# Sorting 50,000 graph edges for scatter and gather: two permutations against one ranking over the whole target

**Trace summary.** How to read it: one execution, slowest core, us unless ns; L and a number is a source line. 1 busy time by engine, 2 the same in 40 slices (tenths; PEclk the granted TensorE clock), 3 DMA queues, 4 the chain that set the end, 5 groups by cost and what they waited for, 6 DMA issues and landing times. The chain is left out here.

```text
span 5658.7 us, 73214 instructions
## 1 busy us (share of the span) xinstructions
PE 2963.5 (52%) x21258; PEld 2540.8 (45%) x21266; DVE 2800.5 (49%) x4804; ACT 471.4 (8%) x1155; POOL 3630.1 (64%) x3569
## 2 busy tenths in 40 slices
PE   4656566464645464464546454256662333436664
PEld 3422222254545454464446354136662333436664
DVE  7799899678525862387328742421114111231113
ACT  1630000000210021001110021000000000100001
POOL 3477587367775777577757777037772777447772
PEclk9998778766956686667756685565555565655555
DMA  0000000052114311341125212221112111211111
GB/s 7 0 1 1 1 1 1 17 130 72 54 53 102 97 52 53 77 125 48 53 52 139 60 53 52 52 86 53 53 53 31 53 53 53 31 41 53 53 53 28
DMA packets 159477, 289.91 MB, mean 51 GB/s; under 512 B 64474, under 2 KB 90168, under 8 KB 159058
## 3 DMA queue, kind: packets, MB, share of 16 engines
q0 software_dynamic: 109824, 199.76, 16.9%
q1 hardware_dynamic: 49484, 87.80, 4.4%
HBM read 261.84 MB, written 25.06 MB: 51 GB/s over the span
## 5 line engine op out<-in xcount | busy, mean ns | idle before, releaser
L915 POOL DMA_INDIRECT held<-table,tsrc x1760 | 1746.9, 993 | 698.8 <-issue 534.4
L970 PE MATMUL ps<-rows_of,member 128*125 128x128 f32 x2544 | 854.2, 468 | 675.0 <-DMA rows_of<-table,sdst 332.6
L970 PEld LDWEIGHTS ps<-rows_of,member 128*125 128x125 f32 x2544 | 638.9, 328 | 700.2 <-issue 700.2
L970 PE MATMUL ps<-held,member 128*125 128x128 f32 x3520 | 599.7, 339 | 655.3 <-DVE held L948 490.8
L970 PEld LDWEIGHTS ps<-held,member 128*125 128x125 f32 x3520 | 549.0, 245 | 676.8 <-issue 676.8
L915 POOL DMA_INDIRECT rows_of<-table_rel,skind x416 | 393.3, 945 | 345.8 <-ACTq L1010 219.3
L1254 PE MATMUL ps<-scores_src,y 125*128 125x100 bf16 x5376 | 445.7, 251 | 276.5 <-DVE y L1199 276.5
L942 DVE TENSOR_TENSOR member<-sloc,ps 128x1000 f32<-128x1000 f16 (+1 forms) x108 | 124.8, 1157 | 924.5 <-PE ps L973 463.1
L915 POOL DMA_INDIRECT rows_of<-table,tsrc x440 | 416.0, 945 | 254.6 <-issue 133.8
L948 DVE TENSOR_TENSOR held<-held,ps 128x1024 f32<-128x1024 f32 (+2 forms) x228 | 268.8, 1179 | 626.2 <-DMA held<-table,tsrc 626.2
L457 POOL DMA_INDIRECT by_source<-at_pair,at_row x400 | 475.6, 1189 | 139.9 <-issue 121.2
(11 more groups left out here) (300 smaller groups left out, 3779.9 us busy)
## 6 DMA issues: line engine op xcount, KB each, us to landing
h<-place_list SPq DMA_DIRECT2D x112, 500.0 KB
held<-table,tsrc POOLq DMA_INDIRECT x1760, 2.5
table_rel<-stage SPq DMA_DIRECT2D x50, 250.0 KB
rows_of<-table,tsrc POOLq DMA_INDIRECT x440, 2.5
rows_of<-table_rel,skind POOLq DMA_INDIRECT x416, 2.5
rows_of<-table,sdst POOLq DMA_INDIRECT x416, 2.5
by_source<-at_pair,at_row POOLq DMA_INDIRECT x400, 2.6
table<-h SPq DMA_DIRECT2D x32, 187.5 KB
```

The lines of the kernel that those rows point to most:

```text
L915: nc.gpsimd.indirect_dma_start(rows[n % slots][:, b * D:(b + 1) * D], None, table, bass.IndirectOffsetOnAxis(ap=index[:, i + b:i + b + 1], ...
L970: last = nc.tensor.matmul(k.ps[0:L, bass.ds(to_acc[b], D)], one, rows[n % slots][:, b * D:(b + 1) * D], start=False, stop=False, skip_grou ...
```

**Old kernel.**

| what | value |
|---|---|
| median of 3 runs | 5645.24 us (5640.21 to 5648.77) |
| profiled execution | 5660.3 us, its span 5658.7 us |
| busy in the span | POOL 64%, PE 52%, DVE 49%, ACT 8% |
| first `place` (by source), DVE at work | from 17.42 us |
| `place` by place in the group | from 109.78 us |
| first `permute` (zeroing matmul) | from 334.20 us |
| `place` by group (its second pass of marks and counts) | from 672.47 us |
| second `permute` | from 754.87 us |
| lists stored, sorting ended | 1075.43 us |
| first store of the four layers' tables | 1135.15, 1740.71, 2346.60, 2953.54 us |

**Reference program.**

```python
def gat_conv(x, src, dst, W, a_src, a_dst, bias):
    n = x.shape[0]
    h = (x @ W).reshape(n, H, C)
    alpha_src = jnp.einsum('nhc,hc->nh', h, a_src)
    alpha_dst = jnp.einsum('nhc,hc->nh', h, a_dst)
    e = jax.nn.leaky_relu(alpha_src[src] + alpha_dst[dst], NEG_SLOPE)
    emax = jax.ops.segment_max(e, dst, num_segments=n)
    ex = jnp.exp(e - emax[dst])
    denom = jax.ops.segment_sum(ex, dst, num_segments=n)
    alpha = ex / denom[dst]
    msg = h[src] * alpha[:, :, None]
    return jax.ops.segment_sum(msg, dst, num_segments=n).reshape(n, H * C) + bias
# four of these (with self loops); then
#   relational: row=src, col=dst, weights by edge type, sum over row
#   neighbour mean: target=src, neighbour=dst
#   concatenation: sum of h[src] over dst, divided by the degree
```

**Change tried.** The order by target is found in one ranking. `rank_in_columns` finds, for each column of 125 edges, how many of each node it has and which edges of the same node lie on earlier lanes, 4 columns a turn (a group is told apart by a vector of three numbers beside the place's one-hot). `segment_starts` makes the start of each node's run in each column by scans, `rank_all` picks each edge's position, and a single `permute` moves the sources; 25 more small products set the first lane of each node, with its self loop and a mark, and one sets the groups' ends. The labels of the other lanes are spread from the marks along the sorted rows in `transposed_lists`. Of the 400 scatters, 150 are issued beside `rank_in_columns`, 150 beside `permute`, and 25 at the end of GpSimd's part of each attention layer, from copies of the indices and pairs. The preparation (`group_points`) runs on GpSimd beside the counting of the first `place`.

```diff
--- before.py
+++ after.py
-BESIDE = 26
+QUAD = 4
+QUADS = CE // QUAD
+EARLY = 300
+LATER = (CE - EARLY) // 4
+END = float(L + 1)
...
+            split(k, dve, k.dst[:, :], k.dst_group[:, :], k.dst_place[:, :], CE)
...
+            ch(dve, nc.vector.tensor_copy(k.late_row[:, :], k.row_of[:, EARLY:]))
+            ch(dve, nc.vector.tensor_copy(k.late_pair[:, :, :], k.pair[:, EARLY:, :]))
+def scatter(k, pool, rows, pairs, first, last):
+    for c in range(first, last):
+        k.nc.gpsimd.indirect_dma_start(
+            k.by_source, bass.IndirectOffsetOnAxis(ap=rows[:, c:c + 1], axis=0), pairs[:, c, :],
+            None).then_inc(k.scattered.sem, 16)
+def place(k, parts, cols, digits, width, padded, chunks, group_row, beside):
...
+def rank_in_columns(k):
+        @block.gpsimd
+        def _(pool):
+            scatter(k, pool, k.row_of, k.pair, 0, EARLY // 2)
+        @block.vector
+        def _(dve):
+            def mark(t):
+                c = slice(QUAD * t, QUAD * (t + 1))
+                if t >= 2:
+                    dve.wait_ge(k.turned.sem, k.turned.at(t - 1))
+                nc.vector.tensor_copy(k.at_place[t % 2][:, :, L:], k.point[:, c, :])
+                nc.vector.tensor_tensor(k.at_place[t % 2][:, :, 0:L], col(k.dst_place[:, c], L),
+                                        row(k.count16[0:LP, 0:L], QUAD), ALU.is_equal)
+                nc.vector.tensor_tensor(k.in_group[t % 2][:, :, :], col(k.dst_group[:, c], G),
+                                        row(k.count16[0:LP, 0:G], QUAD), ALU.is_equal).then_inc(k.marks_ready.sem, 1)
+            def take(t):
+                dve.wait_ge(k.turned.sem, k.turned.at(t + 1))
+                nc.vector.tensor_copy(k.met[:, :, QUAD * t:QUAD * (t + 1)],
+                                      counted(t).rearrange("l (c g) -> l g c", g=G)).then_inc(k.taken.sem, 1)
+            mark(0)
+            mark(1)
+            for t in range(QUADS):
+                take(t)
+                if t + 2 < QUADS:
+                    mark(t + 2)
...
+            def lift(t):
+                act.wait_ge(k.turned.sem, k.turned.at(t + 1))
+                nc.scalar.copy(flat(k.place_rows[:, QUAD * t:QUAD * (t + 1), :]), turned(t)).then_inc(k.lifted.sem, 1)
+            def sift(t):
+                act.wait_ge(k.matched.sem, k.matched.at(t + 1))
+                if t >= 2:
+                    act.wait_ge(k.summed.sem, k.summed.at(t - 1))
+                nc.scalar.activation(k.earlier[t % 2][:, :], matched(t), ACT.Relu,
+                                     bias=k.minus[0:LP, :]).then_inc(k.sifted.sem, 1)
...
+            def turn(t):
+                pe.wait_ge(k.marks_ready.sem, k.marks_ready.at(t + 1))
+                if t >= 2:
+                    pe.wait_ge(k.lifted.sem, k.lifted.at(t - 1))
+                    pe.wait_ge(k.taken.sem, k.taken.at(t - 1))
+                for j in range(QUAD):
+                    nc.tensor.matmul(turned(t)[:, LP * j:LP * (j + 1)], k.at_place[t % 2][:, j, :],
+                                     k.ident16[0:LP, 0:LP], start=True, stop=True)
+                    last = nc.tensor.matmul(counted(t)[:, G * j:G * (j + 1)], k.at_place[t % 2][:, j, 0:L],
+                                            k.in_group[t % 2][:, j, :], start=True, stop=True)
+                last.then_inc(k.turned.sem, 1)
+            def match(t):
+                pe.wait_ge(k.lifted.sem, k.lifted.at(t + 1))
+                if t >= 2:
+                    pe.wait_ge(k.sifted.sem, k.sifted.at(t - 1))
+                nc.tensor.matmul(matched(t), k.ident16[0:LP, 0:LP], row(k.late16[0:LP, 0:LP], QUAD), start=True,
+                                 stop=False, skip_group_check=True)
+                for j in range(QUAD):
+                    to = matched(t)[:, LP * j:LP * (j + 1)]
+                    edge = k.place_rows[:, QUAD * t + j, :]
+                    last = nc.tensor.matmul(to, edge, edge, start=False, stop=False, skip_group_check=True)
+                last.then_inc(k.matched.sem, 1)
+            def add(t):
+                pe.wait_ge(k.sifted.sem, k.sifted.at(t + 1))
+                for j in range(QUAD):
+                    c = 3072 + QUAD * t + j
+                    last = nc.tensor.matmul(k.ps[0:LP, c:c + 1], k.earlier[t % 2][:, LP * j:LP * (j + 1)],
+                                            k.ones16[0:LP, 0:1], start=True, stop=True)
+                last.then_inc(k.summed.sem, 1)
+            turn(0)
+            for t in range(QUADS):
+                if t + 1 < QUADS:
+                    turn(t + 1)
+                match(t)
+                if t:
+                    add(t - 1)
+            add(QUADS - 1)
...
+def segment_starts(k):
...
+            ch(dve, nc.vector.tensor_reduce(k.many[:, :], k.met[:, :, :], AX.X, ALU.add))
...
+            for g in range(G):
+                at = k.running[g % 2]
+                ch(dve, nc.vector.tensor_copy(at[:, 0:1], k.many[:, g:g + 1]))
+                ch(dve, nc.vector.tensor_tensor_scan(at[:, 1:CE + 1], k.ones[0:L, 0:CE], k.met[:, g, :],
+                                                     k.many[:, g:g + 1], ALU.mult, ALU.add))
+                lane, whole = k.begins[:, :, G + g], k.begins[:, :, g]
+                ch(dve, nc.vector.tensor_scalar(k.rounded[:, :], at[:, 0:CE], 1.0 / P, -HALF, ALU.mult, ALU.add))
+                ch(dve, nc.vector.tensor_scalar(k.rounded[:, :], k.rounded[:, :], ROUND, -ROUND, ALU.add, ALU.add))
+                nc.vector.tensor_scalar(whole, k.rounded[:, :], float(P), None, ALU.mult)
+                ch(dve, nc.vector.scalar_tensor_tensor(lane, k.rounded[:, :], -float(P), at[:, 0:CE], ALU.mult, ALU.add))
...
+def rank_all(k):
+            for t in range(turns):
+                if t >= 2:
+                    pe.wait_ge(k.seen.sem, k.seen.at(t - 1))
+                for b in range(B):
+                    last = nc.tensor.matmul(found(t)[:, 2 * G * b:2 * G * (b + 1)], k.place_rows[0:L, B * t + b, :],
+                                            k.begins[:, B * t + b, :], start=True, stop=True)
+                last.then_inc(k.looked.sem, 1)
...
+            for t in range(turns):
+                c = slice(B * t, B * (t + 1))
+                nc.vector.tensor_tensor(k.picks[t % 2][:, :, :], col(k.dst_group[:, c], G), row(k.count16[0:LP, 0:G], B),
+                                        ALU.is_equal).then_inc(k.look_step.sem, 1)
+                dve.wait_ge(k.look_step.sem, k.look_step.at(2 * t + 1))
+                dve.wait_ge(k.looked.sem, k.looked.at(t + 1))
+                picked = k.picked[t % 2][0:LP, 0:B * 2 * G]
+                nc.vector.tensor_tensor(picked.rearrange("p (b n g) -> p b n g", n=2, g=G),
+                                        found(t).rearrange("p (b n g) -> p b n g", n=2, g=G),
+                                        k.picks[t % 2][:, :, :].unsqueeze(2).broadcast_to([LP, B, 2, G]),
+                                        ALU.mult).then_inc(k.seen.sem, 1)
+                dve.wait_ge(k.seen.sem, k.seen.at(t + 1))
+                nc.vector.tensor_reduce(k.pos[0:LP, c], picked.rearrange("p (b x) -> p b x", b=B), AX.X,
+                                        ALU.add).then_inc(k.look_step.sem, 1)
...
+def permute(k):
+        @block.gpsimd
+        def _(pool):
+            scatter(k, pool, k.row_of, k.pair, EARLY // 2, EARLY)
+            pool.wait_ge(k.scattered.sem, k.scattered.at(16 * EARLY))
+        @block.vector
+        def _(dve):
+            for t in range(turns):
+                if t >= 2:
+                    dve.wait_ge(k.marks_free.sem, k.marks_free.at(t - 1))
+                for b in range(B):
+                    c = slice(B * t + b, B * t + b + 1)
+                    lanes(k.to_lane[t % 2][0:LP, b, :], LP, k.lane[0:LP, c], k.va[:, c])
+                    last = chunks(k.to_chunk[t % 2][0:LP, b, :], LP, k.chunk[0:LP, c])
+                last.then_inc(k.marks_ready.sem, 1)
+            for g in range(G):
+                c, u = slice(g, g + 1), g % 2
+                dve.wait_ge(k.marks_free.sem, k.marks_free.at(turns + g - 1))
+                lanes(k.to_lane[u][0:L, 0, :], L, k.first_lane[:, c], k.first_node[:, c])
+                lanes(k.to_lane[u][0:L, 1, :], L, k.first_lane[:, c], k.first_mark[:, :])
...
+                for b in range(B):
+                    last = nc.tensor.matmul(nodes, k.to_lane[t % 2][0:LP, b, :], k.to_chunk[t % 2][0:LP, b, :],
+                                            start=False, stop=False, skip_group_check=True)
+                last.then_inc(k.marks_free.sem, 1)
...
+def order_edges(k):
+    place(k, LP, CMID, G, 26, True, KS, k.sgroup, lambda pool: group_points(k, pool))
+    target_rows(k)
...
+    rank_in_columns(k)
+    segment_starts(k)
+    rank_all(k)
+    permute(k)
...
+            ch(dve, nc.vector.tensor_scalar(k.held_on[:, :], k.begun[:, :], -1.0, 1.0, ALU.mult, ALU.add))
```

(187 more changed lines are left out.)

255 lines of the change are left out of this document (158 added, 97 removed).

**After the run.** Run time went down by 1.8%.

The changed kernel takes 5543.5 us as the median (5539.58 to 5546.38), against 5645.62 us (5640.21 to 5648.77): the ratio is 0.982, 95% interval 0.9803 to 0.9837. It is 102 us faster, 1.8%, where 160 us, 2.8%, were forecast. (A layer sweeps over 57 blocks, not the 55 named above: 228 in four layers.)

What follows compares the result with a forecast made beforehand. VectorE was taken to pace the sorting stage, GpSimd nearly level. Sort 298 us shorter, less 14 for labels and 116 for late scatters, saves 168 us: 5,477, taken as 5,485 us for waits between engines; range 5,410 to 5,580 us.

Steps and rivals of the forecast that it cites:

- The sort: Sorting stage before the attention layers: 965 us removed, 667 us added in its place, so about 298 us shorter.
- Ranking in columns: In the sort: 100 turns of 17 small matmuls at 2.6 us, 260 us, above the 224 us of its 150 scatters.
- The starts: In the sort: 25 groups of six chained operations, near 3.0 us each, with a reduction of 10,000 elements: 92 us.
- The ranks: In the sort: 50 turns of three operations at 1.6 us, 80 us.
- The permutation: In the sort: one permutation, 225 us on VectorE and 224 us of 150 scatters on GpSimd, taken as 230 us.
- Preparation: In the sort: 5 us added for preparation.
- Spreading the labels: After the sort: some fifteen operations over 448 or 512 elements and three trips to TensorE, 14 us added.
- The late scatters: End of each attention layer: 25 at 1.4 us behind GpSimd's gathers, about 6 us covered; 29 us a layer, 116 in four.
- The strongest case for the other side: Ranking turn 4.5 us at a halved clock, scatters beside it 1.8 us: 190 and 30 us more, 5,705 us; slower had 0.05.

**Why the prediction was right, and where its terms were not.**

The forecast was 5,485 us (5,410 to 5,580) and the time is 5543.5 us. Direction and range held, and so did two parts of the mechanism: a shorter sort replaces a long one, and scatters now cost time in the attention layers. The sort shrank by 238 us where 298 were forecast; the misses of the other terms nearly cancel. That the total came so near is in part luck: the largest new term, the ranking in columns, was off by only 19 us although its working was wrong. The gain is 1.8%, clear of noise; the prediction gave 0.93 to "faster" and 0.02 to "the same", and if a change has to reach 2% to count as faster, the outcome is the one with 0.02.

**The main cause.** The new order of the edges alone saves 343 us: with all scatters taken out of both kernels, the attention layers end at 3509.8 us in the old and at 3166.9 us in the new. What came out is 102 us, because of the 400 scatters. In the old kernel they cost 52 us together with their staging copies, as two permutations of about 321 and 308 us, paced by VectorE, covered most of them. In the new one they cost 290 us: 132 in the ranking block, 34 in the permutation, 124 in the layers. Moving 75 of them from the ranking to the next stage, where GpSimd was idle, gave 111 us; moving the 100 late ones out of the layers into that stage gave 95 us. By these numbers the new kernel should be 343 + 52 - 290 = 105 us faster, and it is 102. The two moves together were not run.

**Ranking in columns (100 turns of 17 small matmuls), forecast 260 us as a chain of TensorE; measured 240.7.** The size was near by luck, the step was wrong. The matmuls were priced at 0.18 us each, from a counting loop with one moving column. They ran at 1.13 us for 17, 0.066 us each at a granted clock of 1.00, so the chain was done in 113 us. The other 128 us were GpSimd, alone, issuing 81 more scatters. The prediction had 224 us for the scatters and set them aside as the smaller of two limits; the chain was the smaller one, by far, so that the place of the scatters was the thing to look at. Why the old counting loop took 0.18 us a matmul (2.83 us for 16) was not tested. It was not the clock, which was granted at 1.00 in both loops. TensorE worked 2.40 us and waited 0.43 us for each 16, mostly for the copy of ScalarE; while it worked, a matmul still took 0.15 us. Its queue held 432 register operations of 46 ns, one for each weight load, of which the new, unrolled loop has none; what they cost stays open.

**The starts (where each node's run begins in each column, found on VectorE), forecast 92 us; measured 146.4.** This is the largest mis-sized term. The six operations of a group were priced as if they wrote dense rows. Two of them write 400 half-precision values 100 bytes apart, and took 2.22 and 1.10 us. With the values laid side by side they took 0.57 and 0.37 us, the stage 100.3 us, and the kernel 55.8 us less. The Trainium skill, in "SBUF — State Buffer", section "Door 1: The DMA port swizzle", says that SBUF has lines of 16 bytes and that each access which crosses to a new line pays; the direction agrees with the 2.22 against 0.57 us here. That the layout is the cause is shown; that it acts through these lines was not isolated.

**The ranks (each edge's position is picked), forecast 80 us; measured 79.8.** A turn of three VectorE operations took 1.48 us, 1.6 were forecast; the first products and the splitting of positions into chunk and lane took the rest.

**The permutation, forecast 230 us; measured 247.2.** VectorE and GpSimd were rightly called level, but were treated as independent. Without scatters the stage takes 213.7 us; with them VectorE's own part takes 24 us longer (237 against 213), and GpSimd with the last landings ends some 10 us behind it.

**Preparation, forecast 5 us; measured 16.** The group vectors, 29 operations of GpSimd on 400 values, did not fit beside the counting of the first placing: VectorE waited 14.3 us at the end of that block, 2.8 in the old kernel. Of the rest, VectorE began the counting 2.9 us later, as it now splits the targets into group and place before it, and counted for 20.5 us instead of 18.2 with GpSimd at work beside it. The 5 us of the forecast were set without a row, and the length of GpSimd's part was not priced.

**Spreading the labels, forecast 14 us; measured 8.4.** The difference was not looked into.

**The late scatters, forecast 116 us; measured 124.** GpSimd ends a layer: 25 scatters at 1.49 us (1.4 were forecast, although the prediction itself had read 1.49 from the old kernel) come behind the last gather, and the tail of the sweep covers 6 us, as 31 us a layer are left of 37. Here the mechanism was right: without them a layer goes back from 637 to 606 us.

The strongest case for the other side, a turn of the ranking of 4.5 us at a halved clock, was far off: the turn was 1.13 us at full clock. The granted clock fell to 0.51 only in the 127.6 us after the chain had ended, with TensorE idle, and stood at 0.50 in the two stages behind them. The scatters beside the chain took 1.64 us each from start to start (69 in 113 us), not the 1.8 of that case.

**What to carry to other kernels.**

Work that is free beside a long stage has a price when the stage is made short: before a stage is cut, sum what the other engines hide beneath it, and find each piece a new stage that is at least as long on another engine. Here 226 us of an idle GpSimd lay next to 128 us in which it worked alone. For the price of a VectorE operation look at how its output lies in memory, not at its number of elements alone.

**What the runs showed of the hardware.**

**Scatters and VectorE slow each other.** One scatter from issue to issue takes 1.49 us beside idle engines and 1.63 us beside the permutation's one-hots. VectorE's timeline in the permutation, first with scatters (one pair of slow operations for each scatter, GpSimd's row of that scatter in front), then without:

```profile
660.17 1.33 POOL L196 DMA_INDIRECT by_source<-pair,row_of  x1 [0.30 <-issue]
```

```profile
660.59 0.32 DVE L697 TENSOR_SCALAR place_rows<-count,chunk 125x448 f16<-125x448 f16 x1
660.83 0.67 DVE L694 TENSOR_SCALAR place_rows<-count,lane,va 125x128 f16<-125x128 f16 x1
661.06 0.56 DVE L697 TENSOR_SCALAR place_rows<-count,chunk 125x448 f16<-125x448 f16 x1
661.54 0.30 DVE L694 TENSOR_SCALAR place_rows<-count,lane,va 125x128 f16<-125x128 f16 x1
```

```profile
480.60 0.38 DVE L694 TENSOR_SCALAR place_rows<-count,lane,va 125x128 f16<-125x128 f16 x1
480.82 0.41 DVE L697 TENSOR_SCALAR place_rows<-count,chunk 125x448 f16<-125x448 f16 x1
481.06 0.38 DVE L694 TENSOR_SCALAR place_rows<-count,lane,va 125x128 f16<-125x128 f16 x1
```

The step from one operation to the one after next is 0.46 us without and 0.71 us at the slow pair, so a scatter takes about 0.25 us of VectorE here; over the whole permutation it is 24 us for 150 of them, 0.16 us each. GpSimd loses time too: the scatters beside these rows took 1.33 us each, and 1.19 beside idle engines. The Trainium skill, in "SBUF — State Buffer", section "SBUF: two separate sides", calls the pair of ports that VectorE and GpSimd share an exclusive lock, held for a whole instruction, and says that GpSimd cannot write descriptors while VectorE is in a mode that uses both pairs. That each engine delays the other here agrees with it in direction. The size does not: VectorE lost about 0.25 us beside a scatter of 1.33 us, and its row at 660.59 us, inside that scatter, is a fast one, so it was not shut out for the whole of it. That the lock is the cause was not isolated.

**Gathers of one row are slow.** With a list of zeros every gather of 128 rows read the same row of DRAM: it landed in 83 to 90 us as the median, against 2.5 us with the real lists. From the load behind the attention layers to the store of the output the kernel before took 2079.9 us, and with such lists 2406.1 us. The view is the list of DMA issues of the kernel before without scatters (KB each, us to landing):

```profile
rows_of<-table,tsrc POOLq DMA_INDIRECT x440, 2.5
rows_of<-table_rel,skind POOLq DMA_INDIRECT x416, 87.2
rows_of<-table,sdst POOLq DMA_INDIRECT x416, 90.2
```
